# Two attentions on eight cores: row sums in four column groups, projections in a bank of their own, scaling on GpSimd

### Which function is being tuned?

```python
# layer 0, per head: 64 content and 32 rotary columns
scores = clip(einsum('bhqd,bhkd->bhqk', Q, K), -80, 80)     # Q = [Qc, rope(Qr)], K = [Kc, rope(Kr)]
weights = softmax(where(causal, scores, -inf) / sqrt(96))
x = x + LN((weights @ V) @ W_O)
x = x + LN(quantized_ffn(LN(x)))                            # int8-like rounding, 1024 -> 4096 -> 1024
# layer 1, per head 64 columns, no mask
attn = softmax(einsum('bhqd,bhkd->bhqk', q, k))             # q = (x Wq + b) / 8
x = x + LN((attn @ v) @ out_w.T + out_b)
x = x + LN(ternary_ffn(LN(x)))                              # thresholds from mean(abs(w)) of w_up and w_down
```

### Which lines change?

In the first attention a step's four quarters of 256 columns (two heads, two halves of the queries) go through the ones in four groups of 32 PSUM partitions, two steps' worth behind every odd key step, into one 256-column half bank; the matmul with the values keeps its form. The projections of the next pair become units of 512 columns in a bank of their own, at fixed steps, copied out by ACT (queries) or DVE. There are ten exponential buffers instead of six and the products come four steps behind instead of three. At a block's end DVE copies the result and takes two reciprocals of 128x128 instead of four; GpSimd then issues eight small DMAs that spread the reciprocals over the rows, waits for them and multiplies. The second attention gets the same quarters (DMAs issued by SP, the multiplication left to DVE), five buffers instead of four, weight pieces two in seven steps, all before the last pair, and its output weights in eight loads.

```diff
-NP0 = 6
-LAG0 = 3
-FILL_AT = (2, 7, 12, 17, 22, 27)
+NP0 = 10
+LAG0 = 4
+UNIT_AT = (("q", 0), ("q", 3), ("q", 6), ("q", 9), ("k", 11), ("k", 13), ("k", 19), ("k", 21),
+           ("c", 23), ("s", 25), ("c", 30), ("s", 32))
...
+def l0_ones_at(it):
+    kc = it.f["kc"]
+    if kc % 2 == 0 or kc == 1:
+        return []
+    return [it.e - x for x in range(3 if kc == 3 else 1, -1, -1)]
... l0_gpsimd
+    for g in range(32):
+        e.wait_ge(k.s["v_r0"], 2 * g + 2)
+        if g >= 2:
+            e.wait_ge(k.s["g_nm"], g - 1)
+        for q in range(4):
+            for half in range(2):
+                row = 64 * (q // 2) + 32 * half
+                e.dma_start(out=k.rB0[g % 2][row:row + 32, (q % 2) * 256:(q % 2 + 1) * 256],
+                            in_=k.rdn0[g % 2][32 * q:32 * q + 32, :]).then_inc(k.s["d_rb0"], 16)
+        e.wait_ge(k.s["d_rb0"], 128 * (g + 1))
+        e.wait_ge(k.s["v_c0"], g + 1)
+        e.tensor_tensor(k.attn[:, g * 512:(g + 1) * 512], k.acc0[g % 2][:], k.rB0[g % 2][:], ALU.mult
+                        ).then_inc(k.s["g_nm"], 1)
... l0_tensor
+    def unit(u):
+        if u.n:
+            sem, val = k.l0u[u.n - 1].done
+            e.wait_ge(k.s[sem], val)
...
+            mm = e.matmul(k.psB[:, 1536:2048], a, c[:, lk * S + u.nq * 512:lk * S + (u.nq + 1) * 512],
+                          start=(lk == 0), stop=(lk == 1))
+        mm.then_inc(k.s["t_fl"], 1)
...
-        for hh in range(2):
-            mm = e.matmul(sm[hh * 64:(hh + 1) * 64, it.off:512], k.ones64[:],
-                          p[:, hh * 512 + it.off:(hh + 1) * 512], start=it.first, stop=it.last)
...
+    def denominators(it):
+        if it.first and it.block:
+            e.wait_ge(k.s["v_r0"], 2 * it.block)
+        p = k.pbuf[it.e % NP0]
+        for q in range(4):
+            h, part = q // 2, q % 2
+            lo, end = max(it.off, part * 256), (part + 1) * 256
+            if lo < end:
+                mm = e.matmul(k.psB[32 * q:32 * q + 32, 1024 + lo - part * 256:1280], k.ones64[:, 0:32],
+                              p[:, h * 512 + lo:h * 512 + end], start=it.first,
+                              stop=(it.f["kc"] == 4 * it.f["qb"] + (3 if part else 1)))
+        mm.then_inc(k.s["t_on0"], 1)
...
         scores(it)
+        if it.e in units:
+            unit(units[it.e])
         if it.e >= LAG0:
             product(steps[it.e - LAG0])
+            for x in l0_ones_at(steps[it.e - LAG0]):
+                denominators(steps[x])
... l0_vector, norm
-        if part < 4:
+        if part == 0:
             e.wait_ge(k.s["t_pv"], it.e + 1)
-            c = slice(part * 128, (part + 1) * 128)
-            e.reciprocal(rd[:, c], sm[:, c]).then_inc(k.s["v_r"], 1)
+            if g >= 2:
+                e.wait_ge(k.s["g_nm"], g - 1)
+            e.tensor_copy(k.acc0[g % 2][:], k.psB[:, (g % 2) * 512:(g % 2 + 1) * 512]).then_inc(k.s["v_c0"], 1)
             return
-        e.wait_ge(k.s["v_r"], 4 * g + 4)
-        c0 = it.f["j"] * S + it.f["qb"] * 512
-        e.tensor_tensor(k.attn[:, c0:c0 + 512], pv, rd[:], ALU.mult).then_inc(k.s["v_nm"], 1)
+        e.wait_ge(k.s["t_on0"], it.e + 1)
+        if g >= 2:
+            e.wait_ge(k.s["d_rb0"], 128 * (g - 1))
+        c = (part - 1) * 128
+        e.reciprocal(k.rdn0[g % 2][:, c:c + 128], k.psB[:, 1024 + c:1152 + c]).then_inc(k.s["v_r0"], 1)
... second attention
-NP1 = 4
+NP1 = 5
...
+def l1_piece_at(n):
+    x, y = divmod(n - 3, 7)
+    return 2 * x + (y == 3) if 3 <= n < 64 * 7 and y in (0, 3) else None
...
-    e.dma_start(out=k.owT[:].rearrange("p (k m) -> p k m", m=D),
-                in_=k.h["owt"].rearrange("(k p) m -> p k m", p=128)).then_inc(k.s["w_lo"], 16)
+    for c in range(NCH):
+        e.wait_ge(k.s["a_e"], 64 * 7 + 4 + 6 * c)
+        e.dma_start(out=k.owT[:, c * D:(c + 1) * D], in_=k.h["owt"][c * 128:(c + 1) * 128, :]
+                    ).then_inc(k.s["w_lo"], 16)
...
+    def denominators(j, i):
+        n, b, kc = 64 * j + i, i // 16, i % 16
+        if kc == 0 and n:
+            e.wait_ge(k.s["v_rc"], 2 * (4 * j + b))
+        p = k.pbuf1[n % NP1]
+        for q in range(4):
+            mm = e.matmul(k.psB[32 * q:32 * q + 32, 512:768], k.ones64[:, 0:32], p[:, q * 256:(q + 1) * 256],
+                          start=(kc == 0), stop=(kc == 15))
+        mm.then_inc(k.s["t_on"], 1)
```

More of the change, by code:

```diff
@@ L160, in allocate @@
         x.append(R.take(n + "1", 128, S, BF16))
-    k.pbuf = [R.take(f"pbuf{i}", 128, 1024, BF16) for i in range(NP0)]
-    k.rden0 = [R.take(f"rden0{i}", 128, 512, F32) for i in range(2)]
+    k.pbuf = [R.take(f"pbuf{i}", 128, 1024, BF16) for i in range(8)]
     k.kr = R.take("krot", 128, S, BF16)
@@ L165, in allocate @@
     k.w_uvb = R.take("w_uvb", 128, 2 * D, BF16)
+    R = Region(nc, mid2 + 16384, mid2 + 32768)
+    k.pbuf += [R.take(f"pbuf{i}", 128, 1024, BF16) for i in range(8, NP0)]
+    k.acc0 = [R.take(f"acc0{i}", 128, 512, F32) for i in range(2)]
+    k.rB0 = [R.take(f"rB0{i}", 128, 512, F32) for i in range(2)]
+    k.rdn0 = [R.take(f"rdn0{i}", 128, 256, F32) for i in range(2)]
     R = Region(nc, mid, mid2)
@@ L251, in allocate @@
     k.atot = R.take("atot", 1, 4, F32)
+    k.rden = R.take("rden", 128, 256, F32)
     R = Region(nc, mid, mid2)
@@ L320, in post_tensor @@
         if i == 1 and b == 0:
-            e.wait_ge(rows, 32)
+            e.wait_ge(k.s["v_c0"], 32)
+            e.wait_ge(k.s["v_r0"], 64)
         if i >= 3:
@@ L519, in post_gpsimd, with l0_units @@
             post_scales(e, k, b, NEXT_AT[i])
-NP0 = 6
-LAG0 = 3
-FILL_AT = (2, 7, 12, 17, 22, 27)
+NP0 = 10
+LAG0 = 4
+UNIT_AT = (("q", 0), ("q", 3), ("q", 6), ("q", 9), ("k", 11), ("k", 13), ("k", 19), ("k", 21),
+           ("c", 23), ("s", 25), ("c", 30), ("s", 32))
+def l0_units():
+    units, counts = [], {"a_fl": 0, "v_fl": 0}
+    for j in range(7):
+        seen = {"q": 0, "k": 0, "c": 0, "s": 0}
+        for kind, i in UNIT_AT:
+            x = seen[kind]
+            seen[kind] += 1
+            if kind in "cs" and j > 5:
+                continue
+            u = Kern()
+            u.kind, u.n, u.at = kind, len(units), 40 * j + i
+            u.j, u.g = j + 1, j // 2 + 1
+            u.nq = x if kind in "qk" else (j % 2) * 2 + x
+            sem = "a_fl" if kind == "q" else "v_fl"
+            counts[sem] += 1
+            u.done = (sem, counts[sem])
+            units.append(u)
+    return units
 def l0_plan():
@@ L621, in l0_sync @@
     e.wait_ge(k.s["d_op"], 48 * 8)
-    e.wait_ge(k.s["a_i"], max(l0_made(k, "q", 7), [it for it in steps if it.f["j"] == 6][-1].done[1]))
+    e.wait_ge(k.s["t_fl"], len(k.l0u))
     e.wait_ge(k.s["t_i"], [it for it in steps if it.f["j"] == 6][-1].n + 1)
@@ L867, in l0_vector @@
         clamp(it)
[L868 to L871, removed]
+        for x in todo:
+            norm(*x)
+        todo = []
         if it.e >= LAG0 and steps[it.e - LAG0].last:
[L873 to L876, removed]
+            done = steps[it.e - LAG0]
+            norm(done, 0)
+            norm(done, 1)
+            todo = [(done, 2)]
+        if it.e + 1 in units:
+            unit(units[it.e + 1])
+    for part in range(3):
+        norm(steps[-1], part)
 def l0_scalar(e, k):
@@ L898, in l0_scalar @@
     steps = l0_steps(k)
+    units = {u.at: u for u in k.l0u}
     for it in k.l0:
@@ L905, in l0_scalar @@
             e.wait_ge(k.s["t_i"], it.n + 1)
-            if f["j"] >= 2:
-                e.wait_ge(k.s["t_i"], [s for s in steps if s.f["j"] == f["j"] - 2][-1].n + 1)
-            e.activation(k.qA[f["j"] % 2][:, f["half"] * 1024:(f["half"] + 1) * 1024], slot,
+            e.activation(k.qA[0][:, f["half"] * 1024:(f["half"] + 1) * 1024], slot,
                          AF.Identity).then_inc(k.s["a_i"], 1)
@@ L916, in l0_scalar @@
                          scale=EXP_SCALE, bias=k.nb80[:]).then_inc(k.s["a_i"], 1)
+            u = units.get(it.e)
+            if u is not None and u.kind == "q":
+                e.wait_ge(k.s["t_fl"], u.n + 1)
+                if u.j >= 2 and u.nq == 0:
+                    e.wait_ge(k.s["t_i"], [x for x in steps if x.f["j"] == u.j - 2][-1].n + 1)
+                e.activation(k.qA[u.j % 2][:, u.nq * 512:(u.nq + 1) * 512], k.psB[:, 1536:2048],
+                             AF.Identity).then_inc(k.s["a_fl"], 1)
 FF = (dict(tag="lnq", src1="w1t", src2="w2t"), dict(tag="lnd", src1="wupt", src2="wdnt"))
@@ L1490, in l1_pv_at, with l1_ones_at, l1_norms_at @@
     return at
+def l1_ones_at():
+    at = [[] for _ in range(64 + LAG1 + 1)]
+    for i in range(0, 64, 2):
+        at[i + 3 + (1 if i % 16 == 0 else 0)] += [i, i + 1]
+    return at
+def l1_norms_at():
+    at, todo, pv_at = [], [], l1_pv_at()
+    for n in range(64 * 8 + 16):
+        j, i = divmod(n, 64)
+        ended = []
+        if j and i <= LAG1:
+            ended += [4 * (j - 1) + x // 16 for x in pv_at[64 + i] if x % 16 == 15]
+        if j < 8:
+            ended += [4 * j + x // 16 for x in pv_at[i] if x % 16 == 15]
+        parts = []
```

(63 more changed lines are left out.)

124 lines of the change are left out of this document (70 added, 54 removed).

### What does the profiler show before the change?

How to read it: one execution, slowest core, us unless ns; L and a number is a source line. 1 busy time by engine, 2 the same in 40 slices (tenths; PEclk the granted TensorE clock), 3 DMA queues, 4 the chain that set the end, 5 groups by cost and what they waited for, 6 DMA issues and landing times.

```text
span 2407.4 us, 38046 instructions; the slowest of 8 cores (2400.1 to 2407.4 us)
## 1 busy us (share of the span) xinstructions
PE 2151.4 (89%) x11934; PEld 844.1 (35%) x12069; DVE 1314.0 (55%) x2168; ACT 1368.8 (57%) x1387; POOL 344.9 (14%) x658
## 2 busy tenths in 40 slices
PE   3778888889799999999899999999988789999996
PEld 1322222222344444444433333333323344444442
DVE  4467767667776228301646665566656577445313
ACT  2157666776467324500569999998984366007402
POOL 2100000000542112000400000000003552122002
PEclk9899999999899999999999999999999899999998
DMA  7230001005066762121112212222150166742236
GB/s 191 36 55 16 16 19 23 18 17 176 2 218 220 243 170 84 62 75 49 18 41 66 65 56 70 66 65 65 58 123 18 40 197 210 236 149 78 76 96 214
DMA packets 140456, 222.62 MB, mean 92 GB/s; under 512 B 32132, under 2 KB 69796, under 8 KB 140264
## 3 DMA queue, kind: packets, MB, share of 16 engines
q1 hardware_dynamic: 103704, 172.47, 23.3%
q0 software_dynamic: 36560, 47.72, 8.3%
HBM read 184.76 MB, written 41.94 MB: 94 GB/s over the span
## 4 chain that ended last, share of the span: by engine, by line
PE 70%; DVE 11%; issue 7%; ACT 7%; POOL 3%; DMA 2%; DVEq 0%; ACTq 0%; POOLq 0%; SPq 0%
PE psA L1114 10%; PE psA L1156 8%; PE psB L1156 8%; PE psB L1661 5%; PE psA L1710 5%; PE psB L1114 4%; PE psB L1722 4%; PE psA L730 4%; PE psB L1726 4%; ACT pbuf L914 3%; PE psB L749 3%; PE psA L327 2%; PE psB L753 2%; PE psA L719 2%; PE psA L683 2%
## 5 line engine op out<-in xcount | busy, mean ns | idle before, releaser
L1924 ACT ACTIVATE pbuf<-psA,negb 128x1024 bf16<-128x1024 f32 x512 | 549.8, 1120 | 43.5 <-PE psA L1710 42.2
L914 ACT ACTIVATE pbuf<-psA,nb 128x1024 bf16<-128x1024 f32 (+1 forms) x320 | 300.9, 984 | 115.2 <-PE psA L730 112.5
L1114 PE MATMUL psA<-xT,wb 128*128 128x512 bf16 x1379 | 312.8, 380 | 12.4 <-ACT hbuf L1412 4.8
L1156 PE MATMUL psA<-wb,hbuf 128*128 128x512 bf16 x876 | 229.6, 379 | 1.9 <-DVE s_ss L1368 0.7
L1156 PE MATMUL psB<-wb,hbuf 128*128 128x512 bf16 x881 | 229.9, 379 | 0.8
L1722 PE MATMUL psB<-pbuf,v_km 128*64 128x512 bf16 x1024 | 201.1, 387 | 9.7 <-DVE acc L1816 5.3
L1710 PE MATMUL psA<-qpair,kpair 64*128 64x512 bf16 x1024 | 200.4, 386 | 7.5 <-ACT pbuf L1924 2.8
L1726 PE MATMUL psB<-pbuf,ones 128*64 128x512 bf16 x1024 | 198.7, 381 | 0.0
L1114 PEld LDWEIGHTS psA<-xT,wb 128*128 128x128 bf16 x1408 | 136.9, 98 | 175.9 <-issue 16.3
L840 DVE TENSOR_SCALAR pbuf<-pbuf 128x1024 bf16<-128x1024 bf16 (+1 forms) x320 | 118.6, 371 | 112.2 <-ACT pbuf L914 112.0
L730 PE MATMUL psA<-qA,kA 96*128 96x512 bf16 (+1 forms) x320 | 117.9, 368 | 44.5 <-DVE kA L822 22.3
(11 more groups left out here) (233 smaller groups left out, 3029.6 us busy)
## 6 DMA issues: line engine op xcount, KB each, us to landing
wb<-wq_scr SPq DMA_DIRECT2D x144, 256.0 KB, 2.6
wq_scr<-wb POOLq DMA_DIRECT2D x128, 256.0 KB, 4.7
wraw<-w1t SPq DMA_DIRECT2D x32, 512.0 KB, 4.6
wraw<-w2t SPq DMA_DIRECT2D x32, 512.0 KB, 5.3
al_wf<-wupt SPq DMA_DIRECT2D x64, 256.0 KB, 2.6
al_wf<-wdnt SPq DMA_DIRECT2D x64, 256.0 KB, 2.6
wraw<-wupt SPq DMA_DIRECT2D x32, 512.0 KB, 5.0
wraw<-wdnt SPq DMA_DIRECT2D x32, 512.0 KB, 5.4
```

What stands on the lines that cost most here:

```text
L914: e.activation(k.pbuf[it.e % NP0][:].rearrange("p (h c) -> p h c", c=512)[:, :, it.off:512], slot.rearrange("p (h c) -> p h c", c=512)[:, ...
L1114: mm = e.matmul(ff_pair(k, hc)[:, th * 512:(th + 1) * 512], f.wb[(p * 64 + 2 * hg + c // 4) % NW][:, (c % 4) * 256 + hx * 128:(c % 4) * 25 ...
L1156: return e.matmul(ff_bank(k, tt), f.hbuf[:, hc * 1024 + tt * 128:hc * 1024 + (tt + 1) * 128], w[:, (hc % 2) * 512:(hc % 2 + 1) * 512], sta ...
L1924: e.activation(k.pbuf1[n % NP1][:], k.psA[:, (n % 2) * 1024:(n % 2 + 1) * 1024], AF.Exp, scale=1.0, bias=k.negb[j % 2][:]).then_inc(k.s["a ...
```

### What were the times without the change?

| | us |
|---|---|
| time, median of 3 runs (lowest, highest) | 2412.96 (2410.9, 2524.87) |
| the profiled execution: time, span of the slowest core | 2409.04, 2407.4 |
| busy PE, DVE, ACT, POOL (share of the span) | 2151.4 (89%), 1314.0 (55%), 1368.8 (57%), 344.9 (14%) |
| first attention: first and last start of an exponential (320) | 149.4, 585.7 |
| second attention: first and last start of an exponential (512) | 1229.8, 1821.2 |
| mean granted TensorE clock, slowest core | 0.965 |

### What was expected?

Both attentions were taken to be paced by TensorE, with ScalarE just behind. Savings of 94 us in the first and 40 us in the second sum to 134 us, from 2413 to about 2280 us, range 2245 to 2340.

### Faster or slower?

New time over old: 0.9712, so faster.

The kernel with the change takes 2340.27 us (median of 6 runs, lowest 2336.58), against 2412.96 us before. The ratio of the runs of the two kernels side by side is 0.9712 with a 95% interval of 0.9681 to 0.9744: faster by 2.9%, which on 2412.96 us is some 70 us. Executions in which one die ran at a lower clock are left out of all ratios here; of one experiment, the fifth, only two executions are left, and their times are given instead of a ratio.

The account below looks back on a forecast made before the run.

Parts of the forecast that it names:

- The stage goes to ScalarE's sum: First attention: TensorE falls below ScalarE's pace; 300.9 us exponentials, about 16 query copies, 25 waits: some 342 against 436, 94 saved.
- Half a pair is up to 0.13 us a step: Second attention: halved ones, capped by ScalarE at 0.08 us in 448 steps, 35 us; with some idle time, 40 us saved.
- The pieces and the output weights lie off the path: Weight pieces and output weights of the second attention: claimed to lie off the path; no saving counted for them.
- DVE's fewer reciprocals lie off the path: DVE's reciprocals: taking fewer of them was claimed to lie off the path; no saving counted for it.
- GpSimd as the strongest danger: First attention: if GpSimd's DMAs, landing and multiplication take 14 us a block, not 8, no gain there, kernel near 2400 us.

Follow-up runs that it names:

- the fifth: Changed kernel with the second attention's ones sent behind every step, one step at a time, instead of two steps' worth behind every other; 2389.63 and 2390.8 us.

### Why the time fell, and by half of what was forecast

**The main cause.** In the first attention, two changes together removed TensorE's stops behind DVE, and neither does it alone. Two runs undid one of the two and kept the rest, the changed second attention too. With the projections in their own bank but the ones as before, the first attention took 442 to 451 us (431 to 438 before) and the kernel 2413.61 us, ratio 1.0004 to the kernel before: with a bank given to the units, only one is left for the ones, and TensorE stood 51.5 us, in 30 stops, for four reciprocals to be read out of it. With the quarters but the projections still in the score slots the first attention took 436 to 486 us and the kernel 2430.89 us, ratio 1.0076: TensorE stood 36.4 us for copies out of the slots. With both the stage took 373.5 to 382.0 us (on core 6 it went from 436 to 380) and the kernel had a ratio of 0.9712. The clock does not account for this alone: pairs of heads whose clock stayed at 1.00, with all their projections, took 53.3 us before, 52.4 to 52.6 with the quarters alone, and 46 to 47 with both. The quarters thus do more than halve columns: four groups of 32 partitions put a block's denominators into half a bank with two reciprocals instead of four, and TensorE's wait for them is 8.9 us instead of the 51.5. How much of the rest is the space and how much the columns was not told apart.

The stops cost more than their own length where the clock fell behind them. Before, a 2.14 us stop was followed by 6 us at a granted clock of 0.50 (1.2 GHz), in which a full step took 1.96 us; the mean clock from 160 to 480 us was 0.94, and it is 1.00 after the change. With the quarters alone a 2.15 us stop was followed by 30 us at 0.50, and the stage's mean clock was 0.77 to 0.90 by core. Some stops of the same length had no such fall, and what decides it is not shown.

**"The stage goes to ScalarE's sum", 342 us with 25 us for waits: wrong; this step failed.** The forecast let TensorE fall below ScalarE's pace and set 25 us for the waits that remain. The direction was right and ScalarE's own pace too (1.01 us a step), but the stage took 373.5 to 382.0 us. ScalarE's own work was as forecast (exponentials and query copies 308 us busy, against 317); its waits were 73.4 us and not 25. Two things are in them:

- The last pair of heads took 56.9 us on core 6 where it takes 41.2 with the residual loads spread, because sixteen residual loads run in a burst beside GpSimd's small DMAs: GpSimd waits 8.75 us for them, TensorE 4.22 us for the reciprocals, and then runs 30 us at half clock. With the same loads spread over the pair the stage took 364.2 to 364.7 us and the clock stayed at 1.00; the kernel's median was 2331.69 us, 8.6 less. The Trainium skill, "DMA: Bandwidth & Descriptors", section "Issuing engines are not separate DMA queues", says that transfers started by different engines end up on the same 16 DMA engines and interleave. The trace agrees: the wait was 8.75 us with the DMA engines fully busy at 309 to 358 GB/s, while the waits of this kind up to 510 us were 59.9 us in 29 blocks, 2.1 each.
- The rest, about 22 us over the forecast of 342, is largely TensorE's own work. A full step on TensorE asks for as much time as ScalarE's 1.01 us: scores 0.52, product 0.34 and a share of the ones of 0.14 to 0.17 make 1.00 to 1.03. The 80 units then have no gap to go into, and at 0.43 us each they are 34 us. The forecast did not sum the units again in their new place. With the loads spread, a pair with all its units took 46 to 47 us and the last pair, which has none, 41. With half of the units' matmuls left out, the stage fell by another 9 to 13 us, so all of them are worth, as an estimate, some 18 to 26; 43.7 us of ScalarE's waits are left even then and not explained further.

**"Half a pair is up to 0.13 us a step", 35 to 40 us in the second attention: right mechanism, wrong size.** The forecast took half of the ones' time off a step and stopped at ScalarE's pace. A step went from 1.09 to 1.04 us, not to 1.01. Halving the columns saves 0.11 us a step (0.22 us for the ones of one step before, of two steps now), but matmuls with another tile shape cost about 0.1 us when they begin: product to ones 0.22 us with the same shape, 0.32 with another. Since the ones of two steps go together, half of that falls on each step. With the ones behind every step a step took 1.10 us, and the columns saved were gone. The Trainium skill, "TensorEngine Tiling (Array Packing)", section "Key Properties", says that a change of tiling mode drains TensorE, while a change of tile does not. The trace agrees as far as the price goes, 0.1 us; that the engine drains is not seen in it. Over the 448 steps with projections the stage gained 15.5 us on core 6, 0.035 a step.

**"The pieces and the output weights lie off the path": wrong.** Without the quarters in the second attention, but with the pieces moved and the output weights in eight loads, the last pair ran at 1.01 us a step throughout; before, DVE's wait for pieces there, beside a 2048 KB load of the output weights that took 20 us to land, had delayed its copy, stopped TensorE for 5.30 us and ScalarE for 6.44, and left two steps of 1.53 us behind it. That is 6 to 9 us of the second attention's 17 to 24; the quarters are about 15.

**"DVE's fewer reciprocals lie off the path": wrong as soon as the ones have one bank.** Four reciprocals out of it cost 51.5 us of stops, two out of a half bank 8.9.

**GpSimd as the strongest danger: it did not bind.** A block took it 4.2 us of issue, 2.1 us of waiting for the landing on average and 1.3 us of multiplication, some 7.6 us, near the 8 that the forecast named as harmless. The danger came true for one block on core 6, by another way: beside the burst of loads DVE waited 3.93 us for GpSimd's multiplication.

The sum: forecast -94 and -40 for the two attentions, measured -55.9 and -23.9 on core 6, and +6.4 in the other stages, which were not looked into. Of the 38 us missing in the first attention 15.7 are the burst of loads, and 22 the waits put down above, in the main, to TensorE's own work.

### What carries over to other kernels?

When two stops alternate on one engine, removing either can show nothing at all, so price the remaining stop before judging a part by itself: here the first attention took 442 to 451 and 436 to 486 us with one half each, 431 to 438 before, and 373.5 to 382.0 with both. Small matmuls in their own tile shape should be gathered over several steps, since each change of shape cost about 0.1 us here, and work that is moved to another place on the same engine has to be summed there again. A bulk load that need not come at once should be spread out when small transfers with somebody waiting for them use the same DMA engines.

### What did the runs show of the hardware?

- Stops of TensorE of 1.91, 2.14, 2.15 and 4.22 us were each followed by a stretch at a granted clock of 0.50 or 0.51, of 6 us in the first two cases and 30 in the others. The length of the stop does not set that of the stretch: two stops of 2.1 us in the first pair of heads before had no fall behind them, and TensorE was busy 29.21 of 30 us in one of the long stretches.
- A change of tile shape between matmuls of 512 or 256 columns cost about 0.1 us; with the shape kept, eight more matmuls of 256 columns in four groups of 32 cost 0.22 us (16 took 0.55 us, eight 0.33), as much as one pair of 512 columns: the four groups ran side by side.
- Exponentials of 128x1024 had durations of 1.11 us, but sixteen in a row took 16.18 us, 1.01 each.
- Small transfers within SBUF that mostly kept their reader waiting for some 2 us kept it 8.75 us beside loads at over 300 GB/s, and at most 5.2 us on the same core with these loads spread, at some 260 GB/s.
